# A vision-transformer block on one core: the split parts of x in x's own order, another order of blocks in a step, and x loaded first

**Profile.** The page is one execution under the profiler, slowest core; times in us unless marked ns, Lnnn a source line. Parts: engine busy times, 40 slices in busy tenths (PEclk is TensorE's granted clock), DMA queues, the critical chain, the costliest instruction groups (busy, mean ns, idle before and its releaser), DMA issues.

```text
span 1213.9 us, 25289 instructions
## 1 busy us (share of the span) xinstructions
PE 1090.9 (90%) x8967; PEld 850.1 (70%) x8967; DVE 935.6 (77%) x2054; ACT 853.2 (70%) x1498; POOL 286.6 (24%) x257
## 2 busy tenths in 40 slices
PE   2689898999899999999998999898859999999998
PEld 2467566666666666666666666766539999999997
DVE  5457678787888688878887889786667888788887
ACT  3356767776777777776776677675538888888886
POOL 2111233332333223332333333232220000000000
PEclk7878899999999999999999999999979999999999
DMA  9746666747655565656464646400020111111111
GB/s 123 68 45 67 54 66 61 96 44 67 59 52 52 57 60 49 62 49 58 49 62 49 62 49 60 46 10 9 10 57 21 48 41 40 49 44 40 43 51 42
DMA packets 122242, 62.80 MB, mean 52 GB/s; under 512 B 49403, under 2 KB 121880, under 8 KB 122136
## 3 DMA queue, kind: packets, MB, share of 16 engines
q1 hardware_dynamic: 121848, 60.99, 43.8%
q10 hardware_dynamic: 288, 0.39, 0.1%
HBM read 48.51 MB, written 12.85 MB: 51 GB/s over the span
## 4 chain that ended last, share of the span: by engine, by line
PE 79%; ACT 10%; DVE 5%; issue 3%; DMA 1%; POOL 1%; SPq 0%; DVEq 0%; ACTq 0%
PE bank L841 14%; PE bank L799 11%; PE bank L893 11%; PE bank L801 10%; PE bank L800 10%; PE bank L904 7%; PE bank L924 6%; PE bank L1023 3%; ACT x_hi L621 3%; PE bank L911 3%; ACT kq L657 2%; ACT pT L678 2%; DMA x_wide<-in_x 1%; PE bank L863 1%; PE bank L1037 1%
## 5 line engine op out<-in xcount | busy, mean ns | idle before, releaser
L542 POOL TENSOR_TENSOR sm<-sm,smax 128x512 f32<-128x512 f32 x98 | 102.2, 1042 | 492.4 <-DVE smax L1140 492.4
L549 POOL TENSOR_TENSOR pe_<-pe_,sinv 128x512 f32<-128x512 f32 x98 | 158.6, 1619 | 128.2 <-DVE sinv L1146 128.2
L749 ACT ACTIVATE g<-bank,b_col 128x392 f32<-128x392 f32 x256 | 150.5, 588 | 53.7 <-PE bank L801 44.6
L893 PE MATMUL bank<-vo,zT 128*64 128x512 f32 x784 | 185.4, 593 | 0.4 <-ACT vw L649 0.4
L657 ACT ACTIVATE kq<-bank 128x512 f32<-128x512 f32 x196 | 114.8, 602 | 77.7 <-PE bank L801 64.0
L1137 DVE TENSOR_TENSOR sm<-bank,mask 128x512 f32<-128x512 f32 x98 | 67.5, 688 | 125.1 <-PE bank L904 125.0
L841 PE MATMUL bank<-x_hi,w_hi 48*128 48x256 f32 (+1 forms) x896 | 134.5, 296 | 22.0 <-DVE x_lo L1096 22.0
L1310 DVE TENSOR_TENSOR g_lo<-g,g_hi 128x392 fp32r<-128x392 f32 x192 | 108.6, 566 | 53.9 <-ACT g_hi L757 51.1
L799 PE MATMUL bank<-zT_hi,qk_hi 128*128 128x256 f32 x392 | 121.0, 309 | 23.9 <-DVE zT_lo L1186 17.6
L649 ACT ACTIVATE vw<-bank 128x512 f32<-128x512 f32 x196 | 114.8, 586 | 38.7 <-PE bank L893 37.7
L924 PEld LDWEIGHTS bank<-vw,pT 128*64 128x64 f32 x1568 | 93.8, 139 | 56.3 <-issue 55.1
(11 more groups left out here) (149 smaller groups left out, 2516.7 us busy)
## 6 DMA issues: line engine op xcount, KB each, us to landing
x_wide<-in_x SPq DMA_DIRECT2D x84, 256.0 KB, 10.8
x_narrow<-in_x SPq DMA_DIRECT2D x84, 192.0 KB, 8.0
h_dram<-h SPq DMA_DIRECT2D x98, 64.0 KB, 2.1
h_in<-h_dram SPq DMA_DIRECT2D x64, 98.0 KB
out<-o_sb SPq DMA_DIRECT2D x64, 98.0 KB
w_raw<-in_L_ffn_W SPq DMA_DIRECT2D x1, 511.5 KB
w_late<-in_L_ffn_W SPq DMA_DIRECT2D x1, 511.5 KB
w_raw<-in_L_ffn_W SPq DMA_DIRECT2D x1, 448.0 KB
```

What stands on the lines that cost most here:

```text
L549: pool.tensor_tensor(pe_[:, e, :, :], pe_[:, e, :, :], sinv[:, e, :].unsqueeze(2).to_broadcast([P, HEADS, IMAGES]), ALU.mult).then_inc(p_r ...
L749: act.activation(g[:, ring(j, s, halves, 4), :], bank[ring(j, s, halves, 3)][:, 0:PT], ACT.Gelu, bias=b1_col[:, t:t + 1]).then_inc(gelu_do ...
L893: mm = pe.matmul(wide[a][q * IMAGES:(q + 1) * IMAGES, :], lhs, vo[:, q, :, :], start=True, stop=True)
```

**Starting point.**

| what | before |
|---|---|
| median of 3 runs (lowest to highest) | 1219.38 us (1217.12 to 1219.55) |
| the profiled execution, its time | 1215.64 us |
| its span | 1213.9 us |
| busy: PE / PEld | 1090.9 us (90%) / 850.1 us (70%) |
| busy: DVE / ACT / POOL | 935.6 us (77%) / 853.2 us (70%) / 286.6 us (24%) |
| mean granted TensorE clock | 0.963 of full speed |
| attention steps from 130 to 760 us: PE busy | 250.60 of 270.00 us and 335.16 of 360.00 us |
| experts from 830 us on: PE busy | 356.25 of 383.90 us |

**Computes.**

```python
patches = x.reshape(64, 3, 14, 16, 14, 16).transpose(0, 2, 4, 1, 3, 5).reshape(64, 196, 768)
h = einsum('bsk,ek->bse', patches, tok_w) + tok_b
z = layernorm(h)                              # attention: sequence = 64 images, batch = 196 places
q, k, v = z @ Wq.T, z @ Wk.T, z @ Wv.T        # 8 heads of 64
p = softmax(mask(q @ k.T / 8))
h = h + (p @ v) @ Wo.T
z = layernorm(h)
w = expert_weights(z.mean(axis=1))            # six weights per image, from the router
h = h + sum_e w[e] * (gelu(z @ W1[e] + b1[e]) @ W2[e] + b2[e])
```

**Change tried.** It has three parts. The split parts of x are kept in x's own order, with the four pixel columns of a quarter innermost: ScalarE and VectorE then read runs of 4 elements and write contiguous ones, and TensorE reads every fourth element (16 bytes apart); the embedding's result has images outside and places inside. Within a step, TensorE does the first half of the mix ahead of the scores and the second behind the second scores, and the first transpose of the probabilities ahead of the keys; ScalarE copies its result ahead of the kq copies; the mix waits for one kq copy less. At the start, the memsets of 16 unused rows of x and the wait for them go, one more DMA per first unit fills those rows, and the attention weights are issued only when x's first unit has landed.

```diff
-        x_hi = sb("x_hi", [P, 4, QJ, WIDE * GROUP], F32R, at=one)
-        x_lo = sb("x_lo", [P, 4, QJ, WIDE * GROUP], F32R, at=one)
+        x_hi = sb("x_hi", [P, 4, WIDE * GROUP, QJ], F32R, at=one)
+        x_lo = sb("x_lo", [P, 4, WIDE * GROUP, QJ], F32R, at=one)
...
+            if u < 2:
+                eng.dma_start(x_raw(u)[ROWS:64, :, :],
+                              x[0:GROUP, 0, 0:PATCH, w:w + width(u) * PATCH].rearrange("b i w -> i b w")).then_inc(x_in[u], 16)
...
         def _(sp):
-            sp.wait_ge(cleared, 1)
             load_x(sp, 0)
+            sp.wait_ge(x_in[0], X_DMAS + 16)
             for dst, src in ((wq_raw, wq), (wk_raw, wkv[0:HEADS * DH, :]), (wv_raw, wkv[HEADS * DH:2 * HEADS * DH, :])):
...
-            sp.wait_ge(cleared, 2)
             load_x(sp, 1)
...
-                act.activation(x_hi[0:SPAN, m % 4, :, 0:width(u) * GROUP].rearrange("p j (w b) -> p j w b", b=GROUP),
-                               x_raw(u)[0:SPAN, :, :].rearrange("p b (w j) -> p j w b", j=PATCH)[:, QJ * q:QJ * (q + 1), :, :],
+                act.activation(x_hi[0:SPAN, m % 4, 0:width(u) * GROUP, :],
+                               x_raw(u)[0:SPAN, :, :].rearrange("p b (w j) -> p (b w) j", j=PATCH)[:, :, QJ * q:QJ * (q + 1)],
                                ACT.Copy).then_inc(x_hi_done, 1)
...
-                                   embed_ps[g][:, 0:width(u) * GROUP].rearrange("p (w b) -> p w b", b=GROUP),
+                                   embed_ps[g][:, 0:width(u) * GROUP].rearrange("p (b w) -> p w b", b=GROUP),
...
+                if real(n):
+                    take_p(n, 0)
                 if real(n + 1):
                     for i in range(PAIRS):
                         take_kq(n + 1, i)
                 for m in late[1:]:
                     split_x(m)
                 if real(n):
-                    take_p(n, 0)
                     take_p(n, 1)
...
-                            mm = pe.matmul(embed_ps[g][:, 0:n], w[r, j, :], part[r, m % 4, j % QJ, 0:n],
+                            mm = pe.matmul(embed_ps[g][:, 0:n], w[r, j, :], part[r, m % 4, 0:n, j % QJ],
...
-                    until(pe, kq_done, 4 * min(m + 2, DUOS))
+                    until(pe, kq_done, min(4 * m + 7, 4 * DUOS))
...
-                for e in range(2):
-                    if real(n):
-                        scores(n, e)
-                    if real(n - 1):
-                        mix(n - 1, e)
-                    if real(n):
-                        values(n, e, 0)
-                        values(n, e, 1)
+                if real(n - 1):
+                    mix(n - 1, 0)
+                if real(n):
+                    scores(n, 0)
+                    values(n, 0, 0)
+                    values(n, 0, 1)
+                    scores(n, 1)
+                if real(n - 1):
+                    mix(n - 1, 1)
+                if real(n):
+                    values(n, 1, 0)
+                    values(n, 1, 1)
                 turn_both(n)
...
                 for m in first:
                     embed(m)
+                if real(n):
+                    turn_p(n, 0)
...
                 if real(n):
-                    turn_p(n, 0)
                     turn_p(n, 1)
...
-            dve.memset(x_wide[32:64, :, :], 0.0).then_inc(cleared, 1)
-            dve.memset(x_narrow[32:64, :, :], 0.0).then_inc(cleared, 1)
...
-                dve.tensor_tensor(x_lo[0:SPAN, m % 4, :, 0:n].rearrange("p j (w b) -> p j w b", b=GROUP),
-                                  x_raw(u)[0:SPAN, :, :].rearrange("p b (w j) -> p j w b", j=PATCH)[:, QJ * q:QJ * (q + 1), :, :],
-                                  x_hi[0:SPAN, m % 4, :, 0:n].bitcast(F32).rearrange("p j (w b) -> p j w b", b=GROUP),
-                                  ALU.subtract).then_inc(x_lo_done, 1)
+                dve.tensor_tensor(x_lo[0:SPAN, m % 4, 0:n, :],
+                                  x_raw(u)[0:SPAN, :, :].rearrange("p b (w j) -> p (b w) j", j=PATCH)[:, :, QJ * q:QJ * (q + 1)],
+                                  x_hi[0:SPAN, m % 4, 0:n, :].bitcast(F32), ALU.subtract).then_inc(x_lo_done, 1)
```

More of the change, by code:

```diff
@@ L306, in build @@
         x_in = [sem("x_in0"), sem("x_in1")]
-        consts, zeroed, cleared, prep_pe, prep_ev, prep_hi = \
-            sem("consts"), sem("zeroed"), sem("cleared"), sem("prep_pe"), sem("prep_ev"), sem("prep_hi")
+        consts, zeroed, prep_pe, prep_ev, prep_hi = \
+            sem("consts"), sem("zeroed"), sem("prep_pe"), sem("prep_ev"), sem("prep_hi")
         tw_two_done, tw_pe, tw_hi_done, tw_lo_done = \
@@ L616, in split_x @@
                 if q == 0:
-                    act.wait_ge(x_in[u % 2], X_DMAS * (u // 2 + 1))
+                    act.wait_ge(x_in[u % 2], X_DMAS * (u // 2 + 1) + 16)
                 if m < 4:
```

**Outcome.** New time over old: 1.0592, so slower.

The changed kernel takes 1290.7 us (1288.23 to 1292.29, 4 runs) against 1218.43 us before: a ratio of 1.0592, 95% interval 1.0569 to 1.0614. The profiled execution has a span of 1290.6 us and a mean granted clock of 0.916, where 0.963 stood before.

What follows compares the result with a forecast made beforehand. TensorE was taken to set the time in the attention part. 1219 less 41 (order and loads) less 5 (splits) gave 1173, taken as 1178 us for new waits; range 1155 to 1296, upper end for the strided read.

Steps and rivals of the forecast that it cites:

- TensorE reads strided columns at full rate: Embedding's matmuls: reading x with a 16-byte stride adds no TensorE time; no row showed such a read, so left open.
- The other branch: Embedding's matmuls at half rate: wide pair 0.12 to 0.24 us, narrow to 0.18, adding 121 us, near 1294; chance a third.
- The order of the blocks: Attention steps: the new order removes TensorE's 42.4 us wait before the second transpose of the probabilities, winning 30 to 40 us.
- The loads: Kernel start: x DMAs issued at about 1 us, without the weights beside them, land x some 6 us earlier.
- The faster splits: Splits of x on ScalarE and VectorE: about 80 us less on each, mostly off the path; 5 us by estimate.

**Why the prediction was wrong.**

The main cause of the slowdown: TensorE reads the split parts of x with a step between its columns and then takes a column in 0.91 ns (0.233 us for 256) instead of 0.46 (0.117 us). When the changed kernel was altered in that alone, so that each of these matmuls read as many columns lying side by side (other pixels than the reference asks for), it went from 1290.7 to 1140.2 us.

- **TensorE reads strided columns at full rate.** This is the step that failed: in the sum for 1178 us the strided read of the embedding's matmuls was put at nothing, at two chances in three, with no row behind it; the trace before did show ScalarE at about half rate with its own strided read (2030 ns for 1024 elements, 602 ns for 512 side by side), and that should have weighed more. The other branch, a pair at half rate, was forecast at 0.24 us wide and 0.18 narrow, +121 us, 1294 us in all; measured were 0.23 and 0.18 and 1290.7 us. So the price of a pair was sized rightly and the odds were set wrongly. That the total of that branch came out within 4 us is luck: the step cost 150 us and not 121, and the rest of the change gave 78 us and not 46, as the next points show.
- **What the slow columns cost beyond themselves was missed.** By the times from one TensorE start to the next, the embedding takes 288.5 us after the change and 174.4 us with the columns side by side: 114 us. Another 31 us lie in the key products, the experts' three-part products and the transposes of the probabilities (503.6 against 472.3 us): the granted clock, 1.00 from 130 to 760 us with the columns side by side, is 0.92 there with the step, because it falls to 1.2 GHz during the slow embedding and is still there for the next microseconds (0.50 from 424.7 to 427.7 us in one step). Together that is most of the 150 us.
- **The order of the blocks: right.** Forecast were 30 to 40 us from TensorE's wait, in each step, for ScalarE's first copy of the transposed probabilities (pT). With the old layout put back and the new order and loads kept the kernel took 1177.3 us, 41 us below the kernel before, and that wait, 42.4 us before, no longer appears among TensorE's. By the times from start to start, 37 us of it lie with the transposes of the probabilities (101.6 against 64.4 us).
- **The loads: wrong, but small.** x was to land 6 us earlier; the first split came 0.5 us earlier (22.03 against 22.55 us), although its DMAs were issued 4.4 us earlier. The attention weights had not been what held x up: the six DMAs of x's first unit landed 2.3 to 2.6 us apart before, with these weights issued behind them, and 2.5 to 2.7 us apart after, without them; it was the weights that waited (9.8 to 13.5 us to land behind x, 2.9 to 5.5 us when issued after it). Of the lead of 4.4 us, 3.1 us were left when the first of the six landed, which took 6.5 us instead of 5.1 while the embedding's weights were loading beside it, and 2.3 us when the sixth landed (20.1 against 22.5 us). The first split then waits for a seventh DMA as well, which this very change adds to fill the unused rows, and that one landed at 22.0 us; a run without it was not made. With the old layout put back the first scores began at 50.11 us against 50.12 before.
- **The faster splits: mis-sized.** They were called mostly off the path and put at 5 us. They measured 37 us (1177.3 us with the old layout against 1140.2 us with x's order and the columns read side by side). In the kernel with the old layout, TensorE still waits 15.0 us for VectorE's zT_lo (the low part of the keys' input) and 7.8 us for ScalarE's kq (its copies of the keys' results), work that stands behind the splits on those engines; with the fast splits the first is 5.8 us and the second no longer among its larger waits. An engine that was off the path on average was on it here wherever a short operation queued behind a long one.

The sum that the runs give: 1218 us, less 41 for the order and the loads, less 37 for the faster splits, plus 150 for TensorE's step: 1290. Each term is the difference of two of these kernels, so the sum closes by itself, and the terms depend on what else is in the kernel: beside the strided read the order and the loads were worth 67 us (1357.5 us with the layout alone against 1290.7 us).

The Trainium skill bears on this in "Advanced Engine Details and Errata", section "SBUF Cachelines": lines of 16 bytes, full performance for accesses to the same line, and two hits on a line needed to hide the latency. The 16-byte step, one hit per line, agrees with it: 0.91 ns a column. A step of 8 bytes, run by keeping the four pixel columns as two pairs, does not: two columns share a line there, and a narrow pair still took 0.17 to 0.18 us and the kernel 1289.5 us. For TensorE's fp32r columns the measurement decides: of the three steps that were run, only columns side by side ran at full rate.

**What to carry to other kernels.**

A layout has to be priced on every engine that reads it: here 79 and 94 us of work were taken off two engines that mostly had slack (37 us of it reached the end of the kernel), and 150 us were put on the one that had little, so where a transposing copy is unavoidable it belongs on the engine that can wait, and the matmul's columns stay side by side. When a forecast hangs on one rate that no row shows, that rate is the thing to find out first; a half rate seen on another engine for a strided read was the better guess here. And a change of several parts is best run part by part: the new order and loads with the old layout, 41 us faster, would have been kept.

**What the runs showed of the hardware.**

- TensorE's fp32r column with a step of 8 or of 16 bytes took 0.89 to 0.91 ns (0.229 and 0.233 us for the 256 of a wide pair). With 16 bytes that held at either level of the clock: a wide pair started every 0.23 us at a granted clock of 1.00 and at 0.50 alike. With columns side by side a wide pair started every 0.12 us at 1.00 (0.46 ns a column) and every 0.21 us at 0.50 (the kernel before, 28.0 to 30.3 us), so the step cost little at the lower level.
- The granted clock fell during a run of such matmuls in which TensorE had no idle time: 1.00 from 420.5 to 424.5 us, 0.50 from 424.7 on, and back at 1.00 by 428.1 us, while the key products ran. With the columns side by side it was 1.00 on average over the steps from 130 to 760 us.
- ScalarE's split cost 1.87 ns for each further element when read with a step of 512 bytes in a wide unit and 384 in a narrow one (2028 less 1549 ns over 256 elements, medians), and 0.84 ns when read in runs of 4 elements (1046 less 832 ns); both wrote contiguously.
